# Routing of a mixture of experts: top two on the logits, an unrolled overflow chain, one-hots stored column innermost

### Which function is being tuned?

```python
def _L0_ffn_ref(x, Wr, W1, b1, W2, b2, fw1, fb1, fw2, fb2):
    E = 8; TOP_K = 2; CAP_FACTOR = 1.25; MIN_CAP = 4     # T = 4096 tokens, cap = 1280
    probs = jax.nn.softmax(x_flat @ Wr.T, axis=-1)
    topk_scores, topk_experts = jax.lax.top_k(probs, TOP_K)
    topk_scores = topk_scores / jnp.clip(topk_scores.sum(-1, keepdims=True), 1e-09, None)
    y_fb = _ffn(x_flat, fw1, fb1, fw2, fb2)
    for e in range(E):
        match = topk_experts == e
        elig = match.any(-1) & ~fallback
        pos = jnp.cumsum(elig) - 1
        kept = elig & (pos < cap)
        overflow = elig & (pos >= cap)
        ...                                              # slots take the kept tokens
        y_e = _ffn(x_flat[idx], W1[e], b1[e], W2[e], b2[e])
        y_flat = y_flat.at[idx].add(y_e * w[:, None])
        y_flat = jnp.where(overflow[:, None], y_fb, y_flat)
        fallback = fallback | overflow
...
x = x + 0.5 * ffn(layernorm(x)); x = x + attn(layernorm(x)); x = x + 0.5 * ffn(layernorm(x))
```

### What was edited?

Top two are searched on the logits themselves; the first winner is masked by subtracting 1e30. The weights come from the difference of the two logits: `exp(l2 - l1)`, then `1/(1+g)` and `g/(1+g)`, computed after the positions. The match of both experts is written directly as bfloat16 in expert-major order. The base of each expert's slots is added by a matmul over `base_rows`. In the overflow chain the sum over earlier tiles is a VectorE scan of the eligible flags that precedes three accumulating matmuls, and the loop over experts is written out. The one-hots and their index tables have the 8 columns of a group innermost, so that an operand of one matmul lies at a step of 8 elements.

```diff
-        iota_b = sb("iota_b", [P, P], F16)
-        iota_a = sb("iota_a", [P, NST], F16)
+        iota_b = sb("iota_b", [P, P, HOT], F16)
+        iota_a = sb("iota_a", [P, NST, HOT], F16)
         iota_e = sb("iota_e", [P, NT, E])
-        slot0 = sb("slot0", [P, NT, E])
+        base_rows = sb("base_rows", [P, E, NT], BF16)
...
-        hot_b = [sb(f"hot_b{u}", [P, HOT, P], F16) for u in range(2)]
-        hot_a = [sb(f"hot_a{u}", [P, HOT, NST], F16) for u in range(2)]
-        hot_t = [sb(f"hot_t{u}", [P, HOT, NST], F16) for u in range(2)]
+        hot_b = [sb(f"hot_b{u}", [P, P, HOT], F16) for u in range(2)]
+        hot_a = [sb(f"hot_a{u}", [P, NST, HOT], F16) for u in range(2)]
+        hot_t = [sb(f"hot_t{u}", [P, NST, HOT], F16) for u in range(2)]
...
-        ps_within = bank[3][:, 0:NT]
-        ps_total = bank[4][:, 0:NT]
+        ps_chain = bank[4][:, 0:E * NT].rearrange("p (e i) -> p e i", e=E)
+        ps_fb = bank[3][:, 0:NT + 1]
...
+            po.iota(iota_b[:], [[1, P], [0, HOT]], base=0, channel_multiplier=0, allow_small_or_imprecise_dtypes=True).then_inc(made, 1)
+            po.iota(iota_a[:], [[1, NST], [0, HOT]], base=0, channel_multiplier=0, allow_small_or_imprecise_dtypes=True).then_inc(made, 1)
...
+            const(po.iota(base_rows[0:1], [[CAP, E], [0, NT]], base=0, channel_multiplier=0, allow_small_or_imprecise_dtypes=True))
...
-                ac.activation(r_b[:], r_a[:], ACT.Exp).then_inc(expd, 1)
+                ac.activation(gap_e[:], gap[:], ACT.Exp).then_inc(expd, 1)
...
-                            ac.activation(hot_t[u][:, j:j + 2, :], hot_a[u][:, j:j + 2, :], ACT.Copy,
+                            ac.activation(hot_t[u][:, :, j:j + 2], hot_a[u][:, :, j:j + 2], ACT.Copy,
...
-                step(dv.tensor_reduce(m1[:], ps_logit, AX_X, ALU.max))
-                dv.tensor_tensor(r_a[:], ps_logit, over_e(m1[:]), ALU.subtract).then_inc(shifted, 1)
-                dv.wait_ge(expd, m + 1)
-                step(dv.tensor_reduce(m1[:], r_b[:], AX_X, ALU.add))
-                step(dv.reciprocal(m2[:], m1[:]))
-                step(dv.tensor_tensor(prob[:], r_b[:], over_e(m2[:]), ALU.mult))
-
-                left = prob
+                logits = ps_logit
                 for k in range(TOP_K):
-                    step(dv.tensor_reduce(wk[k][:], left[:], AX_X, ALU.max))
-                    step(dv.tensor_tensor(r_a[:], left[:], over_e(wk[k][:]), ALU.is_equal))
+                    step(dv.tensor_reduce(wk[k][:], logits, AX_X, ALU.max))
+                    step(dv.tensor_tensor(r_a[:], logits, over_e(wk[k][:]), ALU.is_equal))
                     step(dv.scalar_tensor_tensor(r_b[:], r_a[:], -float(E), iota_e[:], ALU.mult, ALU.add))
                     step(dv.tensor_reduce(m1[:], r_b[:], AX_X, ALU.min))
                     step(dv.tensor_tensor(oh[k][:], r_b[:], over_e(m1[:]), ALU.is_equal))
                     if k == 0:
-                        step(dv.scalar_tensor_tensor(match[:], oh[k][:], -2.0, prob[:], ALU.mult, ALU.add))
-                        left = match
-                dv.tensor_tensor(match[:], oh[0][:], oh[1][:], ALU.add)
-                step(dv.tensor_tensor(m1[:], wk[0][:], wk[1][:], ALU.add))
-                step(dv.tensor_scalar(m2[:], m1[:], 1e-9, None, ALU.max))
-                step(dv.reciprocal(m3[:], m2[:]))
-                dv.tensor_tensor(wk[0][:], wk[0][:], m3[:], ALU.mult)
-                step(dv.tensor_tensor(wk[1][:], wk[1][:], m3[:], ALU.mult))
-
-
+                        step(dv.scalar_tensor_tensor(left[:], oh[k][:], -HUGE, ps_logit, ALU.mult, ALU.add))
+                        logits = left[:]
+                dv.tensor_tensor(match_e[:].rearrange("p e i -> p i e"), oh[0][:], oh[1][:], ALU.add).then_inc(match_ready, 1)
+                dv.tensor_tensor(gap[:], wk[1][:], wk[0][:], ALU.subtract).then_inc(shifted, 1)
                 dv.memset(live[:], 1.0)
-                step(dv.tensor_copy(match_e[:], match[:].rearrange("p i e -> p e i")))
-                dv.sem_inc(match_ready, 1)
                 dv.wait_ge(match_counted, m + 1)
                 step(dv.tensor_tensor_scan(upto[:].rearrange("p e i -> p (e i)"), first_free[:].rearrange("p e i -> p (e i)"),
                                            ps_total_e, 0.0, ALU.mult, ALU.add))
@@ -839,38 +827,37 @@
                 step(dv.tensor_tensor(upto[:].rearrange("p e i -> p (e i)"), upto[:].rearrange("p e i -> p (e i)"), ps_total_e, ALU.subtract))
                 step(dv.tensor_tensor(pos[:].rearrange("p i e -> p e i"), upto[:],
                                       ps_within_e.rearrange("p (e i) -> p e i", e=E), ALU.add))
+                dv.wait_ge(expd, m + 1)
+                step(dv.tensor_scalar(m1[:], gap_e[:], 1.0, None, ALU.add))
+                step(dv.reciprocal(wk[0][:], m1[:]))
+                step(dv.tensor_tensor(wk[1][:], gap_e[:], wk[0][:], ALU.mult))
                 dv.wait_ge(over_known, m + 1)
                 over_by = dv.value_load(n_over[0:1, 0:1], min_val=0, max_val=FB_SLOTS)
                 seq = 4
                 with dv.If(over_by > 0):
-                    with dv.Fori(0, E) as e:
-                        of_e = bass.ds(e, 1)
-                        dv.tensor_tensor(elig[:].unsqueeze(2), match[:, :, of_e], live[:].unsqueeze(2), ALU.mult).then_inc(q.elig_ready, 1)
+                    for e in range(E):
+                        dv.tensor_tensor(elig[:], match_e[:, e, :], live[:], ALU.mult).then_inc(q.seq_step, 1)
+                        dv.wait_ge(q.seq_step, e * seq + 1)
+                        dv.tensor_tensor_scan(cum[:, 1:], ones_row[:], elig[:], 0.0, ALU.mult, ALU.add).then_inc(q.elig_ready, 1)
                         dv.wait_ge(q.counted, e + 1)
-                        dv.tensor_tensor_scan(before[:, 1:], ones_row[:], ps_total, 0.0, ALU.mult, ALU.add).then_inc(q.seq_step, 1)
-                        dv.wait_ge(q.seq_step, e * seq + 1)
-                        dv.tensor_tensor(pos[:, :, of_e], ps_within.unsqueeze(2), before[:, 0:NT].unsqueeze(2), ALU.add).then_inc(q.seq_step, 1)
+                        dv.scalar_tensor_tensor(over[:], ps_chain[:, e, :], float(CAP * (e + 1)), elig[:],
+                                                ALU.is_ge, ALU.mult).then_inc(q.seq_step, 1)
                         dv.wait_ge(q.seq_step, e * seq + 2)
-                        dv.scalar_tensor_tensor(over[:].unsqueeze(2), pos[:, :, of_e], float(CAP), elig[:].unsqueeze(2),
-                                                ALU.is_ge, ALU.mult).then_inc(q.seq_step, 1)
-                        dv.wait_ge(q.seq_step, e * seq + 3)
                         dv.tensor_tensor(live[:], live[:], over[:], ALU.subtract).then_inc(q.seq_step, 1)
+                        dv.tensor_copy(pos[:, :, e], ps_chain[:, e, :]).then_inc(q.seq_step, 1)
                         dv.wait_ge(q.seq_step, e * seq + 4)
-                        hold()
                 dv.tensor_scalar(over[:], live[:], -1.0, 1.0, ALU.mult, ALU.add)
-                dv.tensor_scalar(elig[:], live[:], -1.0, 1.0, ALU.mult, ALU.add).then_inc(fb_ready, 1)
-
-                step(dv.tensor_tensor(r_a[:], pos[:], slot0[:], ALU.add))
+                step(dv.tensor_scalar(elig[:], live[:], -1.0, 1.0, ALU.mult, ALU.add))
+                dv.tensor_tensor_scan(cum[:, 1:], ones_row[:], elig[:], 0.0, ALU.mult, ALU.add).then_inc(fb_ready, 1)
+
                 for k in range(TOP_K):
-                    step(dv.tensor_tensor(r_b[:], oh[k][:], r_a[:], ALU.mult))
+                    step(dv.tensor_tensor(r_b[:], oh[k][:], pos[:], ALU.mult))
                     step(dv.tensor_reduce(slot_f[:, k, :], r_b[:], AX_X, ALU.add))
...
-                step(dv.tensor_tensor_scan(before[:, 1:], ones_row[:], ps_total, 0.0, ALU.mult, ALU.add))
-                dv.tensor_copy(fb_count[:], before[:, NT:NT + 1]).then_inc(fb_known, 1)
-                step(dv.tensor_tensor(m1[:], ps_within, before[:, 0:NT], ALU.add))
-
-                step(dv.scalar_tensor_tensor(m2[:], m1[:], float(FB_TILE0 * P), over[:], ALU.add, ALU.mult))
+                dv.tensor_copy(fb_count[:], ps_fb[:, NT:NT + 1]).then_inc(fb_known, 1)
+
+                step(dv.scalar_tensor_tensor(m2[:], ps_fb[:, 0:NT], float(FB_TILE0 * P), over[:], ALU.add, ALU.mult))
...
-                            dv.tensor_tensor(hot[:], iota[:].unsqueeze(1).to_broadcast([P, HOT, n_col]),
-                                             col[:, bass.ds(g * HOT, HOT)].unsqueeze(2).to_broadcast([P, HOT, n_col]),
+                            dv.tensor_tensor(hot[:], iota[:],
+                                             col[:, bass.ds(g * HOT, HOT)].unsqueeze(1).to_broadcast([P, n_col, HOT]),
...
-                pe.matmul(ps_within_e, tri[:], all_e, start=True, stop=True)
-                pe.matmul(ps_total_e, ones[:], all_e, start=True, stop=True).then_inc(match_counted, 1)
+                pe.matmul(ps_total_e, ones[:], all_e, start=True, stop=True)
```

(38 more changed lines are left out.)

### What does the profiler show before the change?

How to read it: one execution, slowest core, us unless ns; L and a number is a source line. 1 busy time by engine, 2 the same in 40 slices (tenths; PEclk the granted TensorE clock), 3 DMA queues, 4 the chain that set the end, 5 groups by cost and what they waited for, 6 DMA issues and landing times.

```text
span 699.5 us, 11063 instructions
## 1 busy us (share of the span) xinstructions
PE 486.3 (70%) x3256; PEld 408.1 (58%) x3256; DVE 369.3 (53%) x998; ACT 318.4 (46%) x689; POOL 309.0 (44%) x365
## 2 busy tenths in 40 slices
PE   1903599999994599999994661138999999960000
PEld 1902499999994244444452660128999999950000
DVE  5279344443332449999998835773444443312411
ACT  4706344444442388888875640253444444410000
POOL 4300676655525755541000000027765556577864
PEclk9999999999998699999998555557999999996555
DMA  8630144444333111110000210003543534322232
GB/s 270 205 113 0 36 108 124 112 109 108 109 88 100 53 34 31 34 30 16 0 1 0 62 60 0 0 8 68 116 111 111 99 112 111 79 77 57 60 90 79
DMA packets 57237, 52.15 MB, mean 75 GB/s; under 512 B 6960, under 2 KB 50096, under 8 KB 57072
## 3 DMA queue, kind: packets, MB, share of 16 engines
q1 hardware_dynamic: 47856, 32.55, 15.4%
q0 software_dynamic: 9344, 19.16, 12.9%
HBM read 31.76 MB, written 19.92 MB: 74 GB/s over the span
## 4 chain that ended last, share of the span: by engine, by line
PE 48%; DVE 25%; POOL 10%; issue 10%; DMA 3%; ACT 2%; DVEq 1%; POOLq 0%; SPq 0%; ACTq 0%
PE bank L1171 19%; PE bank L1162 5%; PE bank L1161 5%; PE bank L1163 5%; POOL yg L571 4%; PE bank L1099 3%; PE bank L1148 3%; DVE x_res L974 2%; PE bank L1224 2%; POOL act L558 2%; POOL zs L558 2%; DVE scan L1031 2%; DVE hot_a L891 2%; PE bank L1243 2%; DVE stats L754 2%
## 5 line engine op out<-in xcount | busy, mean ns | idle before, releaser
L649 ACT ACTIVATE hT<-bank,b_now 128x256 f32<-128x256 f32 x320 | 125.7, 475 | 160.1 <-PE bank L1163 160.0
L501 POOL DMA_INDIRECT xg<-xn_rows,idx_now x160 | 155.4, 971 | 89.7 <-PE bank L1148 48.3
L1171 PE MATMUL bank<-w_sb,hT 128*128 128x128 f32 x1280 | 155.3, 275 | 0.0
L1171 PEld LDWEIGHTS bank<-w_sb,hT 128*128 128x128 f32 x1280 | 149.3, 191 | 0.0
L940 DVE TENSOR_TENSOR y_sb<-bank,r_sb 128x256 f32<-128x256 f32 x80 | 34.0, 425 | 160.5 <-PE bank L1171 160.5
L1161 PE MATMUL bank<-x_hi,w_hi 128*128 128x256 f32 x320 | 97.9, 306 | 0.0
L1162 PE MATMUL bank<-x_lo,w_hi 128*128 128x256 f32 x320 | 90.9, 284 | 0.0
L1163 PE MATMUL bank<-x_hi,w_lo 128*128 128x256 f32 x320 | 90.8, 284 | 0.0
L528 POOL DMA_INDIRECT yg<-y_rows,back x64 | 63.6, 994 | 59.1 <-DVE x_res L974 25.8
L495 POOL COPY idx_now<-slot_tok 128x10 int32 (+1 forms) x16 | 3.4, 213 | 191.8 <-DVE slot_tok L895 191.7
L1162 PEld LDWEIGHTS bank<-x_lo,w_hi 128*128 128x128 f32 x320 | 62.0, 194 | 0.0
(11 more groups left out here) (195 smaller groups left out, 742.2 us busy)
## 6 DMA issues: line engine op xcount, KB each, us to landing
y_rows<-y_sb SPq DMA_DIRECT2D x82, 128.0 KB, 1.9
w_sb<-w_ffn SPq DMA_DIRECT2D x16, 512.0 KB
xn_rows<-xn SPq DMA_DIRECT2D x16, 256.0 KB, 2.3
y_rows<-zeros SPq DMA_DIRECT2D x4, 704.0 KB, 7.6
xg<-xn_rows,idx_now POOLq DMA_INDIRECT x160, 2.9
x_res<-x SPq DMA_DIRECT2D x4, 512.0 KB, 7.3
out<-x_res SPq DMA_DIRECT2D x8, 256.0 KB, 2.4
r_sb<-rows SPq DMA_DIRECT2D x1, 1152.0 KB, 9.1
```

The costliest lines, as they stand in the source:

```text
L501: po.indirect_dma_start(out=xg[u][:, t, :], out_offset=None, in_=xn_rows[m], in_offset=bass.IndirectOffsetOnAxis(ap=idx_now[s][:, u * GT + ...
L649: ac.activation(hT[s][:, c, :], ps_h[s][c], ACT.Gelu, bias=b1_now[e][:, c:c + 1]).then_inc(q.gelu_done, 1)
L1171: ins = pe.matmul(ps_y[s][:, t, :], hT[s][:, c, t * P:(t + 1) * P], w_sb[e][:, I + c * D:I + (c + 1) * D], start=(c == 0), stop=(c == NI - 1))
```

### How long did it take before?

| what | before |
|---|---|
| time, median of 3 runs | 702.4 us (701.24 to 703.01) |
| the profiled execution: time, span | 701.25 us, 699.5 us |
| PE, PEld, DVE, ACT, POOL busy | 70%, 58%, 53%, 46%, 44% |
| chain that ended last | PE 48%, DVE 25%, POOL 10%, issue 10% |
| first routing, from the last logits to the slot map in rows | 34.98 to 71.71 us |
| overflow chain in the second routing | 426.93 to 443.36 us |
| ACT `hot_t`, 64 operations | 24.5 us busy, 60.8 us idle before |
| granted clock of TensorE, 54 to 72 us and 448.5 to 467 us | 1.00 and 0.50 |

### What did the forecast say?

VectorE's serial chain was taken to bound the two routing stretches, other engines waiting. Savings of 7.2 (top two and counts), 4.9 (overflow chain) and 6.4 us (one-hots) sum to 18.5: 702.4 becomes 684 us, 8 in 10 between 678 and 692.

### Faster or slower?

The edit saved 2.3% of the run time.

| what | after |
|---|---|
| time, median of 4 runs | 686.29 us (685.34 to 686.41); the kernel before beside it 701.96 us |
| ratio to before | 0.9773, 95% interval 0.9756 to 0.979 |
| the profiled execution: time, span | 686.41 us, 684.7 us |
| PE, PEld, DVE, ACT, POOL busy | 73%, 60%, 51%, 47%, 46% |
| granted clock of TensorE, 53.3 to 67.6 us and 438.1 to 452.5 us | 1.00 and 0.50 |

What follows compares the result with a forecast made beforehand.

Steps and rivals of the forecast that it cites:

- one for one: In the two routing stretches: time taken from VectorE's serial chain comes off the kernel's end in full, 18.5 us in sum.
- The overflow chain: Second routing only: eight turns of 2.05 us each fall to 1.4 to 1.5 us, 4.9 us off.
- The one-hots: Slot maps: VectorE at about twice the rate, ScalarE sets a period near 1.65 us; 0.4 us off in 16 groups, 6.4 us.
- Top two and counts: Each routing: 4.1 us off between first logits reduction and counting matmul, less work added behind the counts; net 3.6, twice 7.2 us.
- one transposed add: Ahead of the counting matmul: remains with eleven other operations, the stretch estimated at 5.6 us together.
- The start: Program opening: larger index tables lengthen GpSimd's start, taken to be hidden, so no time was charged.
- The side of slower: Whole kernel: it becomes slower instead of faster, through TensorE's reading of the one-hots; chance of slower 0.04.
- The rival: Slot maps: TensorE's stepped reads cost 0.40 us a matmul, 51.2 us for 128 against 32.8, ending at 709 us; slower: 0.04.

### Why was the prediction right, and where it was not?

The forecast was 684 us, 678 to 692, and 686.29 us were measured. The main cause of the gain is the one that was named: both routing stretches are a serial chain on VectorE with the other engines waiting for it, and the change takes whole operations, the loop's ends and the single rate of the one-hots out of it. Between the first reduction of the logits and the finished slot map, the two routings together shed 18.0 us in the trace (2.98, 3.39, 2.47, 5.23, 0.68, 3.26). The forecast was that this comes off the end one for one. The end came only 14.8 us earlier in the same pair of traces: 2.55 us were lost again at the start, and the stretches that the change does not touch took 0.66 us more.

**The overflow chain, forecast at 4.9 us.** It was 5.23 us: the eight turns fell from 16.43 to 11.20 us. With the loop and the late scan put back (and GpSimd's program untouched) the kernel took 692.52 us, 6.2 more. It is the largest single stretch of the table, though the two slot maps and the two top twos each give more together. Of the 0.7 us that a turn lost, about 0.5 was idle time at the loop's end, gone with the loop. The scan ahead of the matmuls and the copy beside the subtraction brought the rest. That division is read from the rows; no kernel put the loop back without the late scan.

**The one-hots, forecast at 6.4 us with a period near 1.65 us.** The two slot maps gave 6.65 us, and ScalarE ran without a pause at 1.59 us a group. The reason given, VectorE at about twice the rate, was right: `hot_a` went from 1.00 to 0.58 us, `hot_b` from 1.22 to 0.68. With only the small operand of the compare in four bytes, in the new order, both fell back to 1.00 and 1.22 us and the kernel took 694.77 us. So it takes both, two-byte operands throughout and the unit step innermost. The Trainium skill states this in "VectorE: DVE Perf Modes", section "What auto-detection actually checks": the engine handles two elements a cycle if every tensor is 16-bit with a step of plus or minus one. By that rule, both undone kernels (the old order, and the four-byte column) should run at the single rate, and their rows agree.

**Top two and counts, forecast at 3.6 us a routing.** They gave 2.98 and 3.15 us (2.47 and 0.68). The mis-sized term is the last operation ahead of the counting matmul. The forecast left 5.6 us for that stretch with an ordinary price for "one transposed add"; it measured 6.35 us because the add took 1.27 us, three times its neighbours' 0.42, with 256 two-byte elements written 32 elements apart. With the softmax, the add in token order and the turning copy put back alone, the kernel took 690.11 us, 3.8 us more, and there add and copy were 0.43 and 0.35 us. The longer time hangs on the transposed two-byte write; the new top two with the old pair of operations was not tried.

**The start, which the forecast took to be hidden.** This is the step that failed: a term was put at nothing that measured 2.55 us. The larger index tables take GpSimd 1.93 and 1.55 us, in place of 0.23 and 0.22, and they stand ahead of the masks in the run of constants that VectorE waits for in full before its first operation. The timeline of before showed it: VectorE's first row began at 6.11 us with GpSimd's last mask as the releaser. After the change it begins at 9.11, and the first reduction of the logits is 2.55 us later. With the tables made behind the masks, under a semaphore of their own that VectorE waits for only ahead of the one-hots, the kernel took 681.56 us, 3.8 us less by the ratios (0.9719 against 0.9773), and the first reduction came 3.75 us earlier. That one wait costs nearly half of what the new order of the one-hots wins in the slot maps: with the old order put back alone, its small tables included, the two maps took 6.7 us more, the start 3.04 us less, and the kernel 689.08 us, only 2.8 us more.

**The side of slower.** The rival was that TensorE reads the one-hots at a step of eight elements and a matmul comes to 0.40 us, in place of 0.11. The effect is there, a third as large. In the kernel with the four-byte column, where TensorE takes a group without a pause, eight matmuls take 1.71 us, 0.21 each, against 0.87 us or 0.11 each in the old order. The 1.71 us contain the last matmul's own 0.37 us, while the next ones start before one ends; so they start (1.71 - 0.37) / 7 = 0.19 us apart, an estimated 1.5 us a group. ScalarE needs 1.59 us a group in the kernel after, and the trace has TensorE's loads wait for it there, so the effect is just covered. Only behind the last group does it show, by some 0.2 us: from ScalarE's end to the map in rows it is 0.76 us, where the kernel before has 0.58. The Trainium skill has a rule for it in "SBUF — State Buffer", section "Door 1: The DMA port swizzle", in its note on cachelines: consecutive accesses within one 16-byte line run at full bandwidth, if a line is hit at least twice, and each access that crosses to a new line pays. At a step of eight two-byte elements every access is in a new line, so every one would pay; the matmul time, about doubled, agrees.

**What is left over.** The code between the first slot map and the second routing, which the change does not touch, took 1.71 us more, and the code behind the second slot map 1.05 us less. The first of these stretches wanders from kernel to kernel, though none of the kernels alters it: 342.15 us in the kernel before, 343.86 after, 342.37 with the late tables, 342.59 with the softmax put back, 343.07 with the four-byte column, 343.28 and 346.15 with the looped chain without and with the added GpSimd instruction, 344.14 with the old one-hots. So a difference of one or two microseconds between two of these kernels can come from there and not from the part that was altered. Part of the 1.71 us shows in the windows of the trace after, where the recurrent layer starts (columns: stretch, its length, busy time of PE, PEld, DVE, ACT and POOL with the number of instructions, granted clock, DMA share, GB/s):

```profile
234.00:236.00 2.00, 2.00 (x4) 0.69 (x3) 0.00 (x0) 0.51 (x1) 1.39 (x3) 0.50 0.15 35
236.00:238.00 2.00, 2.00 (x4) 0.97 (x3) 0.00 (x0) 0.00 (x0) 1.48 (x2) 0.50 0.26 64
238.00:240.00 2.00, 2.00 (x6) 0.94 (x6) 0.00 (x0) 0.16 (x1) 1.61 (x2) 0.80 0.26 66
```

TensorE had idled for 15.4 us ahead of four transposes at 230.35 us, and it stood at half clock, 1.2 GHz. Its first eight convolution matmuls start at 233.26 us and take 6.42 us, at half clock until some point in the last window:

```profile
233.26 6.42 PE L1213 MATMUL bank<-xnT,conv_up 128*128 128x512 f32 x8 [1.83 <-ACT xnT L668]
```

The same eight in the timeline of the kernel before:

```profile
236.80 5.60 PE L1224 MATMUL bank<-xnT,conv_up 128*128 128x512 f32 x8 [1.83 <-ACT xnT L665]
```

There the clock was back 3.9 us behind their start instead of 5.5. (The window from 240 to 242 us of before has a mean of 0.83, so the full clock for 1.3 of its 2 us, from 240.7 on; after, 0.80 gives 1.2 us of full clock, from 238.8 on.) That is 0.8 of the 1.7 us. In the other six kernels these eight matmuls took between 5.11 and 6.62 us. Where the rest went is open.

### What carries over to other kernels?

When a change makes a table larger, look at who waits for the whole set of constants, not for the table; a first operation that starts just as another engine's last constant ends waits for all of them, whatever it reads. A layout is judged at all its readers: the one that nearly doubled VectorE's rate about halved TensorE's and came through only because ScalarE was slower than both (1.59 us a group, against an estimated 1.5 for TensorE). A short serial chain is shortened by taking whole operations and loop ends out of it, each at a price that the rows show, here 0.45 and 0.5 us. And before a difference of a microsecond or two is given to an edit, the stretches that the edit leaves alone are compared too.

### What did the runs show of the hardware that was not expected?

- A VectorE add of 128x256 float32 one-hots with a bfloat16 result written 32 elements (64 bytes) apart took 1.27 us. With a contiguous float32 result it took 0.43 us, and the copy that reads at a step and writes bfloat16 contiguously 0.35 us.
- TensorE's pairs of load and matmul on float16 operands at a step of 16 bytes took 0.21 us each instead of 0.11. In the kernel with the four-byte column eight took 1.67 to 1.71 us at a granted clock of 1.00 (first map) and 1.68 to 1.70 us at 0.50 (second map). The contiguous ones of the kernel before took 0.87 or 0.88 us at either.
- One more short instruction at the start of GpSimd's program went with a first gather 2.4 us later (3.47 us of idle time before it against 1.06) some 70 us on, and with 3.5 us of the kernel's median (695.98 against 692.52, on two chips). A comparison in which an instruction is added on a queue that issues gathers can so be off by several microseconds.
